# Start of the token pipeline and end of the routing in an attention and mixture-of-experts kernel: shared score products, split first waits, moved bias loads, a second row buffer

### Which function is being tuned?

```python
q = (x @ Wq + bq).reshape(B, T, H, Dh)                  # H = Dh = 16
kv = ((x @ Wdown + bdown) @ Wup + bup).reshape(B, T, H, 2 * Dh)
k, v = jnp.split(kv, 2, axis=-1)
att = jnp.einsum('bthd,btgd->bthg', apply_rope(q), apply_rope(k)) / jnp.sqrt(Dh)
out = jnp.einsum('bthg,btgd->bthd', softmax(att), v).reshape(B, T, D)
x = _layernorm(x + out @ Wout + bout)

gate = softmax(einsum('btd,ed->bte', x, Wg)); topk_val, topk_idx = top_k(gate, 2)
topk_val = topk_val / (topk_val.sum(-1, keepdims=True) + 1e-9)
for e in range(8):
    a, b = jnp.split(einsum('btd,hd->bth', x, W1[e]) + b1[e], 2, axis=-1)
    out = out + (einsum('bth,dh->btd', a * sigmoid(b), Wo) + bo) * comb[..., e:e + 1]
x = _layernorm(x + out)
```

### What was edited?

Four things are changed.

- For tiles 0 and 1, VectorE computes the first 8 of the 16 feature planes of the score product (q read from PSUM) and GpSimd the other 8; TensorE starts the sum of these tiles on VectorE's half.
- TensorE's and ScalarE's waits for all early loads become waits for each one where it is first used. The small weight loads go ahead of the q bias on SyncE's queue, the gate's set-up products go one slot earlier, `ones_b` comes from a memset instead of a load and a cast, and ScalarE loads its function table while it waits.
- The loads of `b1` (8 x 512 KB) and `wo` move from ScalarE's queue to SyncE's, each with a wait for what frees its place.
- The last four tiles have a second copy of their rows, `twin`, in the space of `kv`; ScalarE fills it, VectorE writes the second weight into it, and the second send of these tiles reads it. The second sends of tiles 24 to 27 move behind the `rstd` of tile 30.

```diff
+        twin = kv[:].rearrange("p b n -> p (b n)")[:, 0:GT * XW].rearrange("p (t n) -> p t n", n=XW)
-        WEIGHT_LOADS = 3
+        GATE_LOADS = 3
+        SHARED = 2
-        CONST_LOADS = 8
+        CONST_LOADS = 5
 # SyncE
+            sp.dma_start(wdown[:], d["wdown"]).then_inc(wdown_in, 16)
+            sp.dma_start(bdown[:], d["bdown"]).then_inc(bdown_in, 16)
+            sp.dma_start(wup[:], d["wup"]).then_inc(wup_in, 16)
             sp.dma_start(bq_row, d["bq"]).then_inc(bq_in, 16)
-            for name, buf in (("wdown", wdown), ("bdown", bdown), ("wup", wup)):
-                sp.dma_start(buf[:], d[name]).then_inc(w_in, 16)
...
             slots(sp, slot)
+            sp.wait_ge(kv_ready, T)
+            sp.dma_start(wo, d["wo"]).then_inc(wo_in, 16)
+            for half in range(2):
+                sp.wait_ge(scores_ready, T - 1 + half)
+                for e in range(half * E // 2, (half + 1) * E // 2):
+                    sp.dma_start(b1[:, e], d["b1"][e]).then_inc(b1_in, 16)
 # TensorE
-                pe.wait_ge(consts_in, 16 * CONST_LOADS)
+                pe.wait_ge(gate_in, 16 * GATE_LOADS)
+                pe.wait_ge(ones_in, 16)
...
-            pe.wait_ge(w_in, 16 * WEIGHT_LOADS)
-            pe.wait_ge(wq_in, 16)
-            pe.wait_ge(count_consts, 2)
-            pe.wait_ge(lat_ones, 1)
-            pe.wait_ge(bias_step, SPLIT)
+            pe.wait_ge(wdown_in, 16)
             def slot(m, j, steady):
-                if not steady and m == 0 and j == 3:
-                    setup_gate()
+                if m == 0 and j == 3:
+                    pe.wait_ge(consts_in, 16 * CONST_LOADS)
+                    pe.wait_ge(count_consts, 1)
...
-                    pe.wait_ge(sprod_ready, t + 1)
+                    if t < SHARED:
+                        pe.wait_ge(half_ready, t + 1)
+                    else:
+                        pe.wait_ge(sprod_ready, t + 1)
                     for k in range(DH):
+                        if t < SHARED and k == DH // 2:
+                            pe.wait_ge(sprod_ready, t + 1)
                         mm = pe.matmul(ps_s[:, 0:HG], eye[:], sprod[:, b, k], start=(k == 0), stop=(k == DH - 1))
...
+                if m == 0 and j == 2:
+                    setup_gate()
...
+                    if 0 < t <= SHARED:
+                        pe.wait_ge(half_ready, t)
 # ScalarE
-            act.wait_ge(w_in, 16 * WEIGHT_LOADS)
             act.wait_ge(eps_set, 1)
+            act.activation(warm[:], eps[:], ACT.Exp)
+            act.wait_ge(bdown_in, 16)
             def slot(m, j, steady):
-                if m == T // U and j == 4:
-                    act.wait_ge(scores_ready, T)
-                    for e in range(E):
-                        act.dma_start(b1[:, e], d["b1"][e]).then_inc(b1_in, 16)
-                    act.wait_ge(kv_ready, T)
-                    act.dma_start(wo, d["wo"]).then_inc(wo_in, 16)
...
+                    if t >= T - 2:
+                        act.wait_ge(vprod_ready, T - 1)
+                        act.wait_ge(x1_ready, t + 1)
+                        for k in range(T - GT if t == T - 2 else t, t + 1):
+                            act.copy(twin[:, k - (T - GT), 0:D], x1[:, k, 0:D]).then_inc(twin_ready, 1)
 # GpSimd
+            def send_twin(t):
+                pool.wait_ge(twin_ready, t - (T - GT) + 1)
+                send(t, 1, twin[:, t - (T - GT)])
...
+                    d0 = DH // 2 if t < SHARED else 0
...
                 if at == T + 3:
                     for t in range(T - 2 * GT, T - GT):
                         send_first(t)
+                if at == T + 4:
                     for t in range(T - 2 * GT, T - GT):
                         send_second(t)
+                    pool.wait_ge(vprod_ready, T - 1)
+                    pool.tensor_copy(twin[:, :, D:D + 1], second[:, T - GT:T, 0:1]).then_inc(id_set, 1)
                 if at == T + 6:
-                    for t in range(T - GT, T):
-                        send_first(t)
-                    for t in range(T - GT, T):
-                        send_second(t)
+                    pool.wait_ge(id_set, T - GT + 3)
+                    for first, n in GROUPS[-2:]:
+                        for t in range(first, first + n):
+                            send_first(t)
+                        for t in range(first, first + n):
+                            send_twin(t)
 # VectorE
+            def shared_scores(t):
+                dims = DH // 2
+                dve.wait_ge(lx_copied, t + 1)
+                dve.wait_ge(kv_copied, t + 1)
+                qr = ps_q[:, 0:dims * H].rearrange("p (d h o) -> p d h o", h=H, o=1).broadcast_to([P, dims, H, H])
+                kr = kv[:, t, 0:dims * H].rearrange("p (d o g) -> p d o g", o=1, g=H).broadcast_to([P, dims, H, H])
+                dve.tensor_tensor(sprod[:, t, 0:dims].rearrange("p d (h g) -> p d h g", h=H), qr, kr,
+                                  ALU.mult).then_inc(half_ready, 1)
+            dve.memset(ones_b[:], 1.0).then_inc(ones_set, 1)
...
-                if not steady and m == 0 and j == 4:
+                if m == 0 and j == 3:
+                    for t in range(SHARED):
+                        shared_scores(t)
                     dve.wait_ge(gate_mm, 1)
...
+                    of_twin = slice(first - (T - GT), first - (T - GT) + n)
+                    weight = twin[:, of_twin, D + 1] if first >= T - GT else second[:, of, 1]
+                    dve.tensor_tensor(weight, top[:, 0:n, 1], vinv[:, 0:n], ALU.mult).then_inc(route_step, 1)
```

More of the change, by code:

```diff
@@ L241, in postln_kernel @@
         b_mid = vprod_all[:, 1720:1720 + (D + E) // 2].bitcast(BF16)
-        w_in, wq_in, before_in, ones_in = sem("w_in"), sem("wq_in"), sem("before_in"), sem("ones_in")
+        wq_in, before_in, ones_in = sem("wq_in"), sem("before_in"), sem("ones_in")
+        wdown_in, bdown_in, wup_in, gate_in = sem("wdown_in"), sem("bdown_in"), sem("wup_in"), sem("gate_in")
+        ones_set, half_ready = sem("ones_set"), sem("half_ready")
         x_in = [sem(f"x_in{k}") for k in range(GT)]
@@ L278, in postln_kernel @@
         xrow_t, xt_copied, eye_b_set = sem("xrow_t"), sem("xt_copied"), sem("eye_b_set")
+        twin_ready = sem("twin_ready")
         tab_mm = sem("tab_mm")
@@ L390, in _ @@
                 sp.dma_start(xt[:, t], d["xT"][t]).then_inc(xt_in[t], 16)
-            for name, buf in (("wg", wg[:]), ("wout_t", wout_t), ("bout_cols", bout_cols), ("wout", wout[:, :, 0:D]),
+            for name, buf in (("wg", wg[:]), ("wout_t", wout_t), ("bout_cols", bout_cols)):
+                sp.dma_start(buf, d[name]).then_inc(gate_in, 16)
+            sp.dma_start(by_row[:, 0:D], d["bout"]).then_inc(by_in, 16)
+            for name, buf in (("wout", wout[:, :, 0:D]),
                               ("iota8", iota8[:]), ("base8", base8[:]), ("base8", run[:])):
@@ L394, in _ @@
             sp.dma_start(ids[:], d["ids"]).then_inc(ids_in, 16)
-            sp.dma_start(by_row[:, 0:D], d["bout"]).then_inc(by_in, 16)
             def slot(m, j, steady):
@@ L511, in slot @@
                         pe.wait_ge(lx_copied, t)
+                    else:
+                        pe.wait_ge(wq_in, 16)
+                    if 0 < t <= SHARED:
+                        pe.wait_ge(half_ready, t)
                     for c in range(NC):
                         pe.matmul(ps_q[:, 0:D + E], xt[:, jt % GT, c], wq[:, c], start=(c == 0), stop=False)
+                    if not past(1):
+                        pe.wait_ge(ones_set, 1)
+                        pe.wait_ge(bias_step, SPLIT)
                     mm = pe.matmul(ps_q[:, 0:D + E], ones_b[:], bq_split[:], start=False, stop=True)
@@ L518, in slot @@
                         pe.wait_ge(kv_copied, t)
+                    else:
+                        pe.wait_ge(wup_in, 16)
+                        pe.wait_ge(lat_ones, 1)
                     pe.matmul(ps_kv[:], lat[:, jt % 2], wup[:], start=True, stop=True).then_inc(kv_ready, 1)
@@ L781, in _, with send @@
             pool.wait_ge(before_in, 16)
-            pool.wait_ge(ones_in, 16)
             pool.tensor_copy(before_b[:], before[:]).then_inc(count_consts, 1)
-            pool.tensor_copy(ones_b[:], ones[:]).then_inc(count_consts, 1)
-            def send(t, s):
+            def send(t, s, rows):
                 q, n = divmod(t, GT)
@@ L793, in send @@
                 pool.indirect_dma_start(routed_x, bass.IndirectOffsetOnAxis(ap=posi[:, q % 2, n, s:s + 1], axis=0),
-                                        x1[:, t], None).then_inc(sent[s][n], 16)
+                                        rows, None).then_inc(sent[s][n], 16)
             def send_first(t):
@@ L799, in send_first @@
                 pool.wait_ge(x1_ready, t + 1)
-                send(t, 0)
+                send(t, 0, x1[:, t])
             def send_second(t):
@@ L806, in send_second @@
                 pool.wait_ge(id_set, t + 3)
-                send(t, 1)
+                send(t, 1, x1[:, t])
```

(16 more changed lines are left out.)

### What does the profiler show before the change?

How to read it: one execution, slowest core, us unless ns; L and a number is a source line. 1 busy time by engine, 2 the same in 40 slices (tenths; PEclk the granted TensorE clock), 3 DMA queues, 4 the chain that set the end, 5 groups by cost and what they waited for, 6 DMA issues and landing times.

```text
span 733.3 us, 12569 instructions
## 1 busy us (share of the span) xinstructions
PE 636.2 (87%) x3418; PEld 455.6 (62%) x3441; DVE 594.1 (81%) x994; ACT 295.6 (40%) x747; POOL 530.1 (72%) x461
## 2 busy tenths in 40 slices
PE   5899999989998998998976307999999999939894
PEld 3688888878786877786855103444544444518784
DVE  1299999999999999999999534887878887835994
ACT  2224434434343433434323213555555555512564
POOL 3888959898989898989994443666666666637772
PEclk9999999999999999999997657999999999977998
DMA  6311201302212113131101832444444444449962
GB/s 208 80 57 30 82 25 32 116 30 72 73 58 96 49 41 105 39 105 38 36 22 47 306 116 61 150 138 141 137 150 136 146 131 148 135 161 384 360 230 87
DMA packets 48306, 83.57 MB, mean 114 GB/s; under 512 B 6606, under 2 KB 30926, under 8 KB 47215
## 3 DMA queue, kind: packets, MB, share of 16 engines
q1 hardware_dynamic: 33038, 45.71, 20.2%
q0 software_dynamic: 8816, 27.21, 10.3%
q10 hardware_dynamic: 6384, 9.84, 3.8%
HBM read 49.50 MB, written 33.24 MB: 113 GB/s over the span
## 4 chain that ended last, share of the span: by engine, by line
PE 33%; issue 23%; DVE 19%; POOL 18%; DMA 3%; ACT 1%; POOLq 0%; SPq 0%; DVEq 0%; ACTq 0%
DVE ps_o L1053 11%; POOL sprod L827 9%; PE ps_kv L586 4%; PE ps_q L586 4%; PE ps_s L586 4%; PE ps_t L586 4%; PE ps_p L586 4%; PE ps_y L586 4%; PE ps_s L485 3%; POOL w_raw L897 3%; POOL w_lo L841 2%; PE ps_o L570 2%; POOL routed_x L793 2%; DMA routed_x<-x,posi 1%; DMA sprod<-routed_g 1%
## 5 line engine op out<-in xcount | busy, mean ns | idle before, releaser
L485 PE MATMUL ps_s<-sprod,eye 128*128 128x256 f32 x1024 | 233.2, 387 | 18.3 <-POOL sprod L827 16.1
L827 POOL TENSOR_TENSOR sprod<-qt,kv 128x4096 f32<-128x4096 f32 x32 | 229.3, 7167 | 23.1 <-ACT kv L696 19.7
L485 PEld LDWEIGHTS ps_s<-sprod,eye 128*128 128x128 f32 x1024 | 195.7, 193 | 52.1 <-POOL sprod L827 19.7
L1053 DVE TENSOR_REDUCE ps_o<-vprod 128x256 f32<-128x4096 f32 x32 | 141.3, 4416 | 0.0
L998 DVE TENSOR_TENSOR vprod<-ps_p,kv 128x4096 f32<-128x4096 f32 x32 | 141.2, 4413 | 0.0
L875 POOL TENSOR_TENSOR w_raw<-kv,w_raw 128x256 bf16<-128x256 f32 x71 | 46.0, 648 | 72.6 <-ACT w_raw L737 72.5
L793 POOL DMA_INDIRECT routed_x<-x,posi x64 | 64.1, 1002 | 39.9 <-POOL x L805 21.9
L885 POOL DMA_INDIRECT routed_g<-vprod,row_id x71 | 71.3, 1004 | 15.7 <-issue 10.8
L731 ACT COPY xtok<-ps_o 128x512 bf16<-128x512 bf16 x71 | 41.6, 586 | 82.2 <-PE ps_o L570 82.2
L668 ACT COPY ot<-ps_t 128x256 f32<-128x256 f32 x32 | 11.9, 372 | 148.2 <-PE ps_t L504 113.2
L897 POOL TENSOR_TENSOR w_raw<-sprod 128x512 f32<-128x512 f32 x32 | 39.9, 1270 | 7.9 <-DMA sprod<-routed_g 6.7
(11 more groups left out here) (202 smaller groups left out, 1221.2 us busy)
## 6 DMA issues: line engine op xcount, KB each, us to landing
sprod<-routed_g SPq DMA_DIRECT2D x32, 512.0 KB, 7.4
kv<-routed_x SPq DMA_DIRECT2D x71, 129.0 KB, 2.3
w_raw<-in_w_dram SPq DMA_DIRECT2D x8, 1024.0 KB, 5.2
xtok<-in_x_dram SPq DMA_DIRECT2D x32, 128.0 KB, 2.1
sprod<-in_b_dram ACTq DMA_DIRECT2D x8, 512.0 KB, 9.3
out_dram<-vprod ACTq DMA_DIRECT2D x8, 512.0 KB, 4.1
xt<-in_xT_dram SPq DMA_DIRECT2D x31, 128.0 KB, 2.2
routed_x<-pad SPq DMA_DIRECT2D x11, 129.0 KB, 3.7
```

The source lines that it names most:

```text
L485: mm = pe.matmul(ps_s[:, 0:HG], eye[:], sprod[:, b, k], start=(k == 0), stop=(k == DH - 1))
L827: pool.tensor_tensor(sprod[:, b].rearrange("p d (h g) -> p d h g", h=H), qr, kr, ALU.mult).then_inc(sprod_ready, 1)
L1053: dve.tensor_reduce(osum, vprod[:], AX.X, ALU.add).then_inc(norm_step, 1)
```

### What were the times without the change?

| what | value |
|---|---|
| time, median of 3 runs | 735.62 us (734.55 to 735.69) |
| profiled execution, own time | 735.14 us |
| its span | 733.3 us |
| PE busy | 636.2 us (87%) |
| DVE busy | 594.1 us (81%) |
| POOL busy | 530.1 us (72%) |
| ACT busy | 295.6 us (40%) |
| 35 to 350 us: PE, DVE, POOL busy of 315.00 | 301.73, 304.03, 278.68 us |
| 400 to 440 us: PE, DVE, POOL busy of 40.00 | 9.62, 20.49, 18.26 us |

### What did the forecast say?

The prediction took engines waiting for each other at stage 1's two ends as what the change shortens, with VectorE and TensorE nearly full between. It summed 735.6 - 7.0 - 4.5 = 724.1 and forecast 724.0 us, between 720.0 and 728.0.

### Did it help?

Faster: a run takes 1.3% less time than it did.

The changed kernel takes 726.04 us (median of 4 runs, 724.83 to 726.25), against 735.62 us: a ratio of 0.987, with a 95% interval of 0.9853 to 0.9887, so 9.6 us faster, 1.3% of the time. Its profiled execution took 726.07 us, with a span of 724.3 us against 733.3, 9.0 less.

A forecast was written before the change was run, and what follows sets the result against it.

The forecast's parts named there:

- 7.0 us at the start: Start of stage 1: finer waits and a shared product move the third product from 34.77 to about 27.7, gaining 7.0 us.
- 4.5 at the end: End of stage 1: earlier statistics and sends, limited by the padding stores, let stage 2 start 4.5 us earlier.
- the two places and the shift between them: Stage 1: the change acts at its two ends; in between VectorE and TensorE are nearly full and only shift.
- the 0.5 us more for each tile: Full tiles of stage 1: shifted engine phase costs 0.5 us in each of 30 tiles, giving 739; slower had chance 0.02.
- kv of tile 0 ready at 10.5 us: Start of stage 1: TensorE begins near 3.5 us with finer waits, and kv of tile 0 is ready by about 10.5.
- kv of tile 1 at 16.3, and with it the first sum: Start of stage 1: the first sum starts once kv of tile 1 is made, near 16.3 us.
- The first sum at its slow 8.86 us: Start of stage 1: the first sum still takes the slow 8.86 us and ends near 25.
- The third product as soon as kv of tile 2 is made: Start of stage 1: the third product waits for TensorE's next kv and moves from 34.77 to about 27.7 us.
- GpSimd's half, 3.6 us instead of 7.1: First tile: GpSimd, held until about 12.3 us by the token ids, then takes 3.6 us for its half product.
- the send order and tile 31's statistics, 2.0 us: End of stage 1: without bias loads and with tile 30's rstd first, tile 31's rstd moves from 418.49 to 416.5, 2.0 us.
- the landing of the last send: End of stage 1: the twin saves about 0.75 us for each of four sends; they land near 433.5 instead of 438.8.
- padding stores that land last: End of stage 1: padding stores move by only 2.0 us and land near 434.5, so stage 2 gains 4.5, not 5.3.

### Why the prediction came out close, and where its steps missed

**The main cause.** The kernel became 9.6 us faster, 9.0 of them in the profiled execution, and 7.2 of these come from stage 1 starting and ending with shorter waits: about 4.4 us at the start and 3.5 at the end by the traces, less 0.7 lost in the last tile. The other 1.8 us came behind stage 1, where nothing was changed, and no edit is shown to cause them. The full tiles in between run at the same pace (the third score product begins 4.6 us earlier and that of tile 28 4.4). With the start's edits alone the kernel took 0.9945 of the time before (0.9921 to 0.997), with the end's alone 0.9972 (0.9951 to 0.9994), and the first load of stage 2 (the first block load) came 4.65 and 2.86 us earlier, against 7.17 with both. The forecast was 724.0 us, between 720 and 728: 7.0 us at the start and 4.5 at the end. Measured were 726.04 us. That the two are 2.0 us apart is in part luck: the forecast counted 11.5 us where the traces have 7.2, and the 1.8 us without a known cause fell on its side.

**Right: the two places and the shift between them.** It was argued that VectorE and TensorE are nearly full between the ends and only shift. They did: from the third score product to that of tile 28 it took 304.3 us before and 304.4 after, so the 0.5 us more for each tile, named as the strongest way to lose time, did not come.

**Mis-sized: the start, 7.0 us against 4.6 at the third product.** Four terms went into it. (Its own rows give a little less than 7.0: the first sum from 16.3 with its 8.86 us ends at 25.2, the third product began 3.1 us behind that end before, and so comes at 28.2, not at 27.7.)

- *kv of tile 0 ready at 10.5 us.* It was copied by 12.3, and GpSimd's first product began behind it at 12.43; the token ids, which were to hold GpSimd until 12.3, were dealt with at 11.84. TensorE began at 3.74 as forecast (3.5), but its next product needs the tokens of tile 1, which landed at 6.7; it idled 1.82 us. The split wait let the first operation go and left the chain waiting for the next load.
- *kv of tile 1 at 16.3, and with it the first sum.* The sum began at 19.40. The gate's set-up products had run before in TensorE's idle time ahead of the first product (it idled 3.3 us behind them); one slot earlier they stand on its path. The chain of work of the changed kernel (start us, us, what) reads:

```profile
11.66 0.85 PE ps_t L522 x4
12.51 1.51 PE ps_r L476 x8
14.02 0.85 PE ps_r L479 x4
14.87 0.85 PE ps_r L481 x4
15.72 1.96 PE ps_q L538 x4
17.68 0.22 PE ps_q L542
17.91 1.71 PE ps_kv L550 x2
19.61 7.01 PE ps_s L503 x32
```

  The forecast left out the 3.2 us of the three `ps_r` rows. Issuing these products twice left the third product at 30.2 us, but in that run the first issue and the kv product in front of it ran faster (0.96 us instead of 1.72 for the same 8 products), so their price alone was not isolated. How much of it is on the path is bounded by two traces. With the start's edits alone they ran faster, and were over at 13.1; TensorE then waited 1.03 us for VectorE, which reads q from its PSUM bank for the shared product, and the sum began at 18.00 us, 1.4 earlier. In the changed kernel VectorE was done with the bank at 14.67 and the next product of q began at 15.58; with the start's edits alone it began 0.15 us behind VectorE (14.03 and 14.18). So the gate products held it up by about 0.8 us on their own; ahead of that the shared product's hold on the bank, which the forecast left out too, would have set the pace.
- *The first sum at its slow 8.86 us.* It took 7.22, which gave 1.6 us back. Before, the granted clock was 0.83 over 20 to 30 us, after TensorE had idled 3.3 us for the first product; after, it was 1.00 there, with TensorE busy all of the 10 us. Windows of 20 to 30 us, before and after (us, then busy time of PE, PEld, DVE, ACT and POOL, granted clock, share of the DMA engines, GB/s):

```profile
20.00:30.00 10.00, 7.15 (x25) 6.04 (x26) 0.00 (x0) 0.26 (x1) 10.00 (x3) 0.83 0.41 106
```

```profile
20.00:30.00 10.00, 10.00 (x47) 8.12 (x46) 9.01 (x15) 3.59 (x7) 6.15 (x3) 1.00 0.50 133
```

  The idle time alone is not shown to be the cause: with the start's edits alone TensorE idled 1.03 us, the clock read 0.50 over 14 to 19 us, and the sum took 8.35.
- *The third product as soon as kv of tile 2 is made.* ScalarE had the exponential of tile 0 ahead of the copies of q and kv, and that waited for VectorE, which was still splitting the output bias: the sum ended at 26.6, the maximum started at 27.89, 1.3 us later. It cost the third product about 0.5 us: TensorE had kv of tile 2 at 28.93, and ScalarE began to copy it at 29.44.

**Not foreseen: what the shared product is worth.** The forecast counted GpSimd's half, 3.6 us instead of 7.1, as what starts the first sum. With GpSimd doing both products alone (0.9895 of the time before, 0.9858 to 0.9931), the first sum began at 19.55 us instead of 19.40: TensorE was not there sooner. The gain that sharing has, 2.1 us at the third product and 0.6 at the first block load, comes from GpSimd being done earlier and no longer holding up VectorE's bias split (the row of 0.43 us that became 7.27). The Trainium skill, "SBUF — State Buffer", section "Who interferes with whom", says that a VectorE instruction with two inputs in SBUF contends with a GpSimd instruction that reads SBUF, and that the one that comes second is blocked for the whole of the other. This case's traces agree: the subtraction ended 0.3 us after the 7.17 us product, while VectorE's `vprod` product, with one input in PSUM, kept its 4.41 us beside GpSimd everywhere.

**Right: the send order and tile 31's statistics, 2.0 us.** A fixed point of both traces is VectorE's last sum of the product with v, that of tile 31. Rstd of tile 31 started 13.03 us behind the start of this sum before, 11.04 after. What it carries to the sends is another operation, the gate's exponential of tiles 28 to 30 (`gexp`), which stands on ScalarE behind tile 31's statistics. Before, the statistics waited for rstd of tile 30, which stood on GpSimd behind four second sends, although TensorE's projection was over at 414.7:

```profile
414.34 0.96 POOL L793 DMA_INDIRECT routed_x<-x,posi  x1 [0.84 <-POOL x L805]
415.33 0.57 POOL L837 TENSOR_TENSOR rstd<-veps,mhalf 128x1 f32<-128x1 f32 x1
...
416.76 0.36 ACT L647 ACTIVATE res<-ps_y 128x256 f32<-128x256 f32 x1
...
418.32 0.21 ACT L660 ACTIVATE gexp<-gdiff 128x24 f32<-128x24 f32 x1
```

In the changed kernel they start with the end of the projection:

```profile
411.04 0.38 ACT L672 ACTIVATE res<-ps_y 128x256 f32<-128x256 f32 x1 [1.36 <-PE ps_y L565]
...
412.61 0.20 ACT L685 ACTIVATE gexp<-gdiff 128x24 f32<-128x24 f32 x1
```

So `gexp` comes 10.86 us behind the start of the last sum over v instead of 12.86, and the first send of the last group 16.20 instead of 18.24. The reason given was half right: the order of the sends is enough, and the 2.9 us that the issue of bias loads took from ScalarE are then on no path to the end. With those loads back on ScalarE's queue, and the new order kept, the kernel took 0.986 of the time before (0.9822 to 0.9898), `gexp` came 10.79 us and the first send 16.14 us behind that sum (with the second row buffer taken out, 10.86 and 16.24), and rstd of tile 31, which came 1.3 us later, held nothing up. Whether moving the loads alone, in the old order, would have given the 2.0 us too was not run.

**Mis-sized: the landing of the last send.** The forecast had the last send land 5.3 us earlier against the rest (its two terms, 2.0 and 3.0, make 5.0). Its issue moved by 5.5 (9.2 less the 3.7 by which the last sum over v had moved): 2.0 by the order of the sends, 3.5 by the second row buffer, which brings the last send from 12.5 us behind the first of its group to 9.0. The forecast held the gain down to 4.5 us by padding stores that land last. What landed last was still the last send, and it took longer. The windows of the changed kernel (busy time of each engine, granted clock, share of the DMA engines, GB/s):

```profile
424.00:428.00 4.00, 1.22 (x4) 0.92 (x4) 1.03 (x6) 0.30 (x1) 3.09 (x5) 0.50 0.92 291
428.00:432.00 4.00, 0.00 (x0) 0.00 (x0) 0.00 (x0) 0.00 (x0) 0.00 (x0) 0.50 0.43 103
```

  The sends now go out while the padding stores do: the 16 DMA engines are 92% busy, and the last send takes 4.68 us to land instead of 2.61. They also follow each other every 1.3 us instead of every 2.0; no run separates the two, so that the stores cause the longer landing is read from the overlap and not shown. Of 5.5 us 2.1 are given back there, and about 3.5 reach the block stage. With the second row buffer taken out (0.9899 of the time before, 0.9859 to 0.994) the last send goes out 3.8 us later and lands in 2.57, and the first block load comes only 1.7 us later.

**Not foreseen: 0.7 us lost in the last tile.** Its sum on TensorE took 9.99 us, 8.86 before. The changed kernel's windows over that sum:

```profile
380.00:384.00 4.00, 4.00 (x10) 3.14 (x10) 2.72 (x12) 2.18 (x8) 2.93 (x5) 0.50 0.19 66
384.00:388.00 4.00, 4.00 (x18) 3.42 (x17) 4.00 (x7) 0.00 (x0) 1.88 (x3) 0.88 0.20 68
```

  TensorE had idled 3.65 us before it, in both kernels. Over the first 4 us of the sum it was granted half its clock, 1.2 GHz, in the changed kernel, and 0.64 of full speed in the kernel before. Of the six variants four took 8.6 to 8.9 us for this sum, and two 9.78 and 9.94. No edit separates the two sorts: the variant with the start's edits alone took 8.86, the one with the end's alone 9.78, the one without the second row buffer 9.94 and the one without sharing 8.86. What makes the clock fall earlier or later there was not found.

**Open: the last 1.8 us.** From the first block load to the end the changed kernel took 291.8 us, the kernel before 293.7. The six variants, with the same work there, took between 290.7 and 294.6 (725.7 less 434.99 with the start's edits alone; 725.3 less 430.75 with the bias loads on ScalarE's queue). So the 1.8 us lie within what this part varies by from one profiled execution to another; the edits were not shown to cause it.

### What carries over to other kernels?

When a wait for many loads is split, follow the one engine that then runs without a gap, and add up its list: work that hid in the old wait is on the path now, and halving another engine's operation does not start this one sooner once that engine is no longer waited for. A small VectorE subtraction or cast on SBUF beside a long GpSimd product can cost up to the whole of the long one (7.27 us instead of 0.43 here), so put such operations where the other engine is idle. Where an engine waits, look also at what stands behind the waiting operation in its list: here the wait for one tile's rstd held up the gate's exponential of a whole group. Transfers that are brought forward into a stretch where the DMA engines are already full can give part of the gain back in their landing time (2.1 of 5.5 us here).

### What did the runs show of the hardware that was not expected?

- A VectorE subtraction of two 128x264 tensors in SBUF took 0.43 us alone, 1.27 beside two GpSimd subtractions of 2.52 us together, and 7.27 us beside a 7.17 us GpSimd product. A cast of the same width went from 0.30 to 3.61 us.
- TensorE's speed at the start differs between kernels with the same instructions there: the first 8 gate products took 1.72 us in the changed kernel and 0.96 in three of the variants with the same start, and in those three the granted clock then read 0.50 over 14 to 19 us. In the changed kernel it read 1.00 throughout 4 to 19 us, while the four products of q took 1.97 us there and 1.06 from 26.91 on: the granted clock alone does not tell the level at the very start.
- The last indirect send of 128 rows took 2.6 to 2.7 us to land when it was issued some 3.5 us behind the last padding store, and 3.6 to 4.7 beside them, with the DMA engines 92% busy in the changed kernel.
